# Context and quantised layers: rows normalised by ScalarE with scale and offset, largest values taken one sequence later

## Chip, cores and metric

The kernel runs on one core of one Trainium2 chip. The metric is the device time of one execution in microseconds (us). A core has five engines that run their own instruction queues in order and meet through semaphores: TensorE (PE; PEld is its weight load), VectorE (DVE), ScalarE (ACT), GpSimd (POOL), and SyncE (SP), whose queue here issues the DMA transfers between HBM and the on-chip memory (SBUF). Matrix products land in PSUM.

## The reference, cut to what matters

The model is two decoder blocks over x of shape (8, 256, 512): eight sequences of 256 rows with 512 features. Each sub-layer is added to its input and the sum is normalised per row. The change touches the second and third sub-layer.

```python
def _layernorm(x, axis=-1, eps=1e-05):
    m = jnp.mean(x, axis=axis, keepdims=True)
    v = jnp.var(x, axis=axis, keepdims=True)
    return (x - m) / jnp.sqrt(v + eps)

def _L0_xattn_ref(q, k, v):                       # q = x, k = v = context
    scaled = jnp.einsum('bsd,bse->bde', q, k) * (1.0 / jnp.sqrt(dk))
    attn = jax.nn.softmax(scaled, axis=1)
    return jnp.einsum('bde,bse->bsd', attn, v)

def _L0_ffn_ref(x, weight, weight_scale, bias):
    scale = jnp.maximum(jnp.max(jnp.abs(x)) / 448.0, 1e-07)     # one scale for all of x
    x_q = (x / scale).astype(jnp.float8_e4m3fn).astype(jnp.float32)
    return jnp.einsum('bsi,oi->bso', x_q, weight * weight_scale) + bias

x = _layernorm(x + _L0_attn_ref(x, ...))
x = _layernorm(x + _L0_xattn_ref(x, ctx_2048, ctx_2048))        # context layer
x = _layernorm(x + _L0_ffn_ref(x, ...))                         # quantised layer
```

The quantised layer needs the largest magnitude of its whole input, so it is gathered while the context layer produces that input, one value per partition and sequence (`abs_max`).

## The kernel before

Layers follow each other as blocks; a block ends when all engines have reached its end. The context layer (`context_layer`, L788) is followed by the preparation of weights (`prepare_attention`), then by the quantised layer (`quantized_layer`, L1077).

Both layers go through the eight sequences b = 0 to 7 one at a time; a sequence is two tiles of 128 rows x 512. Every compute engine runs the same order, written by `ahead_by_one`: step b is split(b+1), head(b), turn(b+1), tail(b-1). So while one sequence is in its middle part, the next one is being split and the previous one is being closed. Buffers of inputs come in pairs, chosen by b modulo 2. Steps 2 to 5 run in a loop of the engines' own (`Fori`), two steps per pass; SyncE's loop has two passes too.

Context layer, per sequence:

- split: ScalarE casts the context c to bf16 (`cx_cs_hi`, L889), VectorE casts x (`cx_qs_hi`, L932); GpSimd subtracts to get the remainders, first `cx_cs_lo` (L917), then `cx_qs_lo` (L919).
- turn: TensorE transposes c into `cx_vt_ps` (L859); ScalarE casts it (`cx_vt_hi`, L895), once TensorE's products of the sequence that used that buffer before are finished; VectorE makes the remainder (`cx_vt_lo`, L936).
- head: TensorE multiplies the scores `cx_s_ps` of four tiles, each product as three bf16 products (L129); for each tile VectorE takes the largest value (L942), ScalarE the exponential (`cx_prob`, L902) and the weighting (`cx_probs_hi`, L910), VectorE the remainder (`cx_probs_lo`, L952).
- tail: TensorE multiplies `cx_o_ps`; VectorE adds the residual (L959) and takes mean and variance (L51 to L56, `cx_var` L101); GpSimd raises the variance to the power -0.5 (`cx_rstd`, L923); VectorE waits for that, normalises the two tiles (L107: subtract the mean, multiply by rstd) and takes the largest magnitude (L963, counted by `max_done`).

TensorE's own order is head(b), turn(b+1), tail(b-1): the transposes for the next sequence stand ahead of the products of the previous one.

SyncE's queue in the steady state is, in this order: `load_next`: x (L834) and c (L836) of a sequence, two sequences ahead of the one whose split freed the buffer; then `finish`: wait for `max_done` of b, store the rows of b (L824), wait until they are stored; then reload the residual buffer with sequence b+2 (L840). With the indices of the code, the reload for b is followed by the loads of x and c of sequence b+4.

Quantised layer, per sequence: ScalarE makes three scalings of x (L1137 to L1139), VectorE rounds (L1152 to L1162), TensorE transposes and multiplies (L1190, L1198), ScalarE copies the transposed tile between the two (L1143). GpSimd adds the bias to the residual buffer `ff_res` as soon as its reload has landed (L1176, in head(b)), and behind that, in its queue, comes the power of the previous sequence (L1180, in tail(b-1)). VectorE closes as in the context layer. SyncE stores sequence b (L1106), waits until it is stored, and reloads `ff_res` with b+2 (L1119).

The last layer of the kernel already normalises by ScalarE: VectorE makes `mo_off` = -mean x rstd (L2374), and ScalarE computes x x rstd + `mo_off` (L2295).

Of the kernel before, what the change touches and what calls it, by code (L numbers as in the profile page):

```python
# [9 lines left out]
ALU = mybir.AluOpType  # L10
ACT = mybir.ActivationFunctionType
AX = mybir.AxisListType
# [91 lines left out]
def close_rows(dve, b, x, mv, rstd, rstd_ready, ln_done):  # L104
    dve.wait_ge(rstd_ready, b + 1)
    for i in range(NT):
        dve.tensor_scalar(x[:, i, :], x[:, i, :], mv[:, 0, i:i + 1], rstd[:, i:i + 1], ALU.subtract, ALU.mult).then_inc(ln_done, 1)  # L107


class Kept:  # L110
# [677 lines left out]
def context_layer(k, x_in, x_out, weights):  # L788
# [5 lines left out]
    with ExitStack() as local:  # L794
# [8 lines left out]
        prob, probs = sb("cx_prob", [P, KT, DM]), split_pairs("cx_probs", [P, KT, DM])  # L803
        top, neg_top, total, inv = (sb(f"cx_{x}", [P, KT]) for x in ("top", "neg_top", "total", "inv"))
        bn, mv, var, rstd = sb("cx_bn", [P, NT, 6]), sb("cx_mv", [P, 4, NT]), sb("cx_var", [P, NT]), sb("cx_rstd", [P, NT])
        (x_in0, x_in1, c_in0, c_in1, turned, vt_hi, vt_lo, c_hi, c_lo, q_hi, q_lo, scored, top_done, neg_done, exp_done, inv_done,
         p_hi, p_lo, out_done, ln_steps, o_read, var_ready, rstd_ready, ln_done, max_done, stored0, stored1, res_in0, res_in1) = (sem(x) for x in (
             "x_in0", "x_in1", "c_in0", "c_in1", "turned", "vt_hi", "vt_lo", "c_hi", "c_lo", "q_hi", "q_lo", "scored", "top_done", "neg_done", "exp_done",
# [7 lines left out]
        @block.sync  # L816
        def _(sp):
            def load(b, par):
                sp.dma_start(xq[par][:], rows(x_in, b)).then_inc(x_loaded[par], 16)
                sp.dma_start(cv[par][:], rows(ctx_rows, b)).then_inc(c_loaded[par], 16)  # L820

            def finish(b, n, par):
                sp.wait_ge(max_done, b + 1)
                sp.dma_start(rows(x_out, b), res[par][:]).then_inc(stored[par], 16)  # L824
                sp.wait_ge(stored[par], 16 * (n + 1))
            for par in range(2):
                load(par, par)
                sp.dma_start(res[par][:], rows(x_in, par)).then_inc(res_loaded[par], 16)
            weights.load(k, sp)

            def load_next(b, par):

                sp.wait_ge(q_lo, b + 1)
                sp.dma_start(xq[par][:], rows(x_in, b + 2)).then_inc(x_loaded[par], 16)  # L834
                sp.wait_ge(turned, b + 1)
                sp.dma_start(cv[par][:], rows(ctx_rows, b + 2)).then_inc(c_loaded[par], 16)  # L836

            def finish_and_reload(b, n, par):
                finish(b, n, par)
                sp.dma_start(res[par][:], rows(x_in, b + 2)).then_inc(res_loaded[par], 16)  # L840
            load_next(0, 0)
            with sp.Fori(0, B // 2 - 2) as i:
                for par in range(2):
                    load_next(2 * i + par + 1, 1 - par)
                    finish_and_reload(2 * i + par, i, par)
            load_next(B - 3, 1)
            for par in range(2):
                finish_and_reload(B - 4 + par, B // 2 - 2, par)
            for par in range(2):
                finish(B - 2 + par, B // 2 - 1, par)  # L850
# [33 lines left out]
        def _(act):  # L884
# [23 lines left out]
            def weigh(b, par, m):  # L908
                act.wait_ge(inv_done, KT * b + m + 1)
                act.activation(probs[par][0][:, m, :], prob[:, m, :], ACT.Copy, scale=inv[:, m:m + 1]).then_inc(p_hi, 1)  # L910
            ahead_by_one(act, split, turn, head, none)

        @block.gpsimd
        def _(pool):
            def split(b, n, par):
                pool.wait_ge(c_hi, b + 1)
                pool.tensor_tensor(cs[par][1][:], cv[par][:], cs[par][0][:], ALU.subtract).then_inc(c_lo, 1)  # L917
                pool.wait_ge(q_hi, b + 1)
                pool.tensor_tensor(qs[par][1][:], xq[par][:], qs[par][0][:], ALU.subtract).then_inc(q_lo, 1)  # L919

            def tail(b, n, par):
                pool.wait_ge(var_ready, b + 1)
                pool.tensor_tensor(rstd[:], var[:], k.neg_half[:, 0:NT], ALU.pow).then_inc(rstd_ready, 1)  # L923
            ahead_by_one(pool, split, none, none, tail)

        @block.vector
        def _(dve):
# [10 lines left out]
            def head(b, n, par):  # L938
                for m in range(KT + 2):
# [9 lines left out]
                    if 0 <= m - 2:  # L949
# [2 lines left out]
                        dve.scalar_tensor_tensor(probs[par][1][:, r, :], prob[:, r, :], inv[:, r:r + 1], probs[par][0][:, r, :],  # L952
                                                 ALU.mult, ALU.subtract).then_inc(p_lo, 1)

            def tail(b, n, par):
                x = res[par]
                dve.wait_ge(out_done, b + 1)
                dve.wait_ge(res_loaded[par], 16 * (n + 1))
                dve.tensor_tensor(x[:], o_ps[:].rearrange("p (i d) -> p i d", i=NT), x[:], ALU.add).then_inc(o_read, 1)  # L959
                dve.wait_ge(o_read, b + 1)  # L960
                close_layer(dve, b, x, bn, mv, var, rstd, ln_steps, var_ready, rstd_ready, ln_done)
                dve.wait_ge(ln_done, NT * (b + 1))
                dve.tensor_reduce(k.abs_max[:, b:b + 1] if isinstance(b, int) else k.abs_max[:, bass.ds(b, 1)], x[:], AX.XY, ALU.max,  # L963
                                  apply_absolute_value=True).then_inc(max_done, 1)
            ahead_by_one(dve, split, turn, head, tail)

# [108 lines left out]
def quantized_layer(k, x_in, x_out):  # L1077
# [6 lines left out]
    with ExitStack() as local:  # L1084
# [6 lines left out]
        coarse, fine = pairs("coarse", [P, NT, DM], FP8), sb("fine", [P, NT, DM])  # L1091
        diff, xq, xqt = sb("diff", [P, NT, DM]), sb("xq", [P, NT, DM], BF16), sb("xqt", [P, KT, L], BF16)
        bn, mv, var, rstd = sb("bn", [P, NT, 6]), sb("mv", [P, 4, NT]), sb("var", [P, NT]), sb("rstd", [P, NT])
        x_loaded, res_loaded, stored = ([sem(f"{y}{i}") for i in range(2)] for y in ("x_in", "res_in", "stored"))
        (scaled_done, coarse_done, fine_done, size_done, diff_done, picked, xq_done, biased, turned, xqt_done, out_done,
         summed, ln_steps, var_ready, rstd_ready, ln_done) = (sem(y) for y in (
# [35 lines left out]
        def _(act):  # L1132
# [8 lines left out]
            def head(b, n, par):  # L1141
                act.wait_ge(turned, b + 1)
                act.copy(xqt[:], qt_ps[:]).then_inc(xqt_done, 1)  # L1143
            ahead_by_one(act, split, none, head, none)

        @block.vector
        def _(dve):
# [16 lines left out]
            def tail(b, n, par):  # L1164
                dve.wait_ge(out_done, b + 1)
                dve.wait_ge(biased, b + 1)
                dve.tensor_tensor(res[par][:], o_ps[par][:], res[par][:], ALU.add).then_inc(summed, 1)
                dve.wait_ge(summed, b + 1)
                close_layer(dve, b, res[par], bn, mv, var, rstd, ln_steps, var_ready, rstd_ready, ln_done)
            ahead_by_one(dve, none, none, head, tail)  # L1170

        @block.gpsimd
        def _(pool):
            def head(b, n, par):
                pool.wait_ge(res_loaded[par], 16 * (n + 1))
                pool.tensor_tensor(res[par][:], res[par][:], row_of(k.b_ffn, NT), ALU.add).then_inc(biased, 1)  # L1176

            def tail(b, n, par):
                pool.wait_ge(var_ready, b + 1)
                pool.tensor_tensor(rstd[:], var[:], k.neg_half[:, 0:NT], ALU.pow).then_inc(rstd_ready, 1)  # L1180
            ahead_by_one(pool, none, none, head, tail)

# [1300 lines left out]
```

## Time and profile before

| | us |
|---|---|
| median of 3 runs | 2620.92 |
| lowest and highest run | 2619.57, 2623.13 |
| profiled execution | 2625.13 |
| its span | 2623.4 |
| VectorE busy in the span | 1765.6 (67%) |
| TensorE busy in the span | 2007.9 (77%) |
| ScalarE busy in the span | 1180.8 (45%) |

The profile comes from one execution. A row of the timeline gives the start, the duration, the engine, the line, the operation with its output and inputs, and in brackets the idle time before it and what ended that. Engines that end in q or ld are the queue or the weight load of that engine. A window's row gives what each engine was busy between two times.

### The profile page before, as it was taken

Reading aid. Unit: us, or ns where it says so; the run is one execution under the profiler, and the core shown is the slowest. Engines: PE = TensorE matmul, PEld = TensorE weight load, DVE = VectorE, ACT = ScalarE, POOL = GpSimd, SP = SyncE. Lnnn points to the kernel's source line nnn. Section 1 sums busy time; section 2 is a strip of 40 time slices with the busy share of each in tenths; the row PEclk is TensorE's granted clock in tenths of the full one; section 3 lists DMA queues with packets and bytes.
Section 4 is the critical chain, followed back from the end, with each engine's and each line's share of the span. In section 5 each row is a group of like instructions: output and inputs, shape, how many; then the busy total and the mean of one; then the engine's idle time right before and its main releaser. Section 6 shows DMA issues by size and latency. Waiting matters only on the chain. (4 is left out here: it accounts for less than half of the span.)

```text
span 2623.4 us, 52256 instructions
## 1 busy us (share of the span) xinstructions
PE 2007.9 (77%) x17755; PEld 1437.5 (55%) x17923; DVE 1765.6 (67%) x3502; ACT 1180.8 (45%) x2804; POOL 939.9 (36%) x825
## 2 busy tenths in 40 slices
PE   7899999999999999996773579999985221216991
PEld 6787878787887878784331245555552121113550
DVE  8557566565656575754686847787774899973446
ACT  6344434344443444442444237666662644422443
POOL 0244434443444444443221201111121456743444
PEclk9999999999999999997896789899997555557995
DMA  9100000000000000001432310000001234314335
GB/s 318 45 0 2 24 2 24 1 25 1 25 0 26 0 26 0 2 16 56 151 109 72 128 49 9 25 25 32 33 17 48 90 56 96 81 40 138 116 113 204
DMA packets 77613, 146.18 MB, mean 56 GB/s; under 512 B 7316, under 2 KB 16884, under 8 KB 77460
## 3 DMA queue, kind: packets, MB, share of 16 engines
q1 hardware_dynamic: 70164, 123.58, 14.8%
q0 software_dynamic: 7296, 20.49, 2.4%
q8 instruction: 104, 1.70, 0.3%
q14 instruction: 49, 0.40, 0.0%
HBM read 108.56 MB, written 35.49 MB: 55 GB/s over the span
## 5 line engine op out<-in xcount | busy, mean ns | idle before, releaser
L712 POOL TENSOR_TENSOR ys_lo<-y,ys_hi 128x256 bf16<-128x256 f32 x128 | 86.0, 672 | 622.4 <-ACT ys_hi L578 622.4
L129 PE MATMUL bc_ps<-xt_hi,win_hi 128*128 128x256 bf16 x1024 | 282.9, 276 | 15.0 <-issue 15.0
L129 PE MATMUL bc_ps<-xt_lo,win_hi 128*128 128x256 bf16 x1024 | 283.1, 276 | 0.7 <-issue 0.7
L129 PE MATMUL bc_ps<-xt_hi,win_lo 128*128 128x256 bf16 x1024 | 282.8, 276 | 0.0
L707 POOL TENSOR_TENSOR mixs_lo<-mix,mixs_hi 128x768 bf16<-128x768 f32 x128 | 212.0, 1657 | 93.4 <-ACT mixs_hi L573 93.4
L570 ACT ACTIVATE decay<-decay 128x768 f32<-128x768 f32 x128 | 108.3, 846 | 275.8 <-DVE decay L612 275.8
L599 DVE TENSOR_TENSOR xv_lo<-xz_ps,xv_hi 128x256 bf16<-128x256 f32 x128 | 54.3, 424 | 230.0 <-ACT th L568 230.0
L129 PE MATMUL xz_ps<-win_hi,xt_lo 128*128 (+1 forms) x1024 | 178.1, 219 | 0.0
L129 PE MATMUL xz_ps<-win_hi,xt_hi 128*128 (+1 forms) x1024 | 178.1, 219 | 0.0
L129 PE MATMUL xz_ps<-win_lo,xt_hi 128*128 (+1 forms) x1024 | 178.1, 219 | 0.0
L612 DVE SCALAR_TENSOR_TENSOR decay<-e_ps,run_col,far 128x256 f32<-128x256 f32 (+1 forms) x512 | 177.6, 410 | 0.3
L596 DVE TENSOR_TENSOR bc_lo<-bc_ps,bc_hi 128x512 bf16<-128x512 f32 x128 | 88.3, 690 | 131.7 <-ACT bc_hi L565 131.3
L567 ACT CAST xv_hi<-xz_ps 128x256 bf16<-128x256 f32 x128 | 47.7, 373 | 272.1 <-PE xz_ps L129 272.1
L1555 DVE TENSOR_REDUCE at_neg_top<-at_s_ps 128x2 f32<-128x512 f32 (+1 forms) x192 | 123.4, 685 | 59.7 <-PE at_s_ps L1401 59.0
L129 PE MATMUL xz_ps<-xt_hi,win_hi 128*128 128x256 bf16 x512 | 139.6, 273 | 1.8 <-DVE st L657 1.8
L129 PE MATMUL xz_ps<-xt_lo,win_hi 128*128 128x256 bf16 x512 | 139.6, 273 | 0.0
L129 PE MATMUL xz_ps<-xt_hi,win_lo 128*128 128x256 bf16 x512 | 139.6, 273 | 0.0
L620 DVE TENSOR_TENSOR mix<-g_ps,decay 128x768 f32<-128x768 f32 x128 | 122.5, 957 | 22.3 <-ACT decay L570 21.4
L1665 POOL TENSOR_TENSOR at_rms<-at_ms,neg_half 128x16 f32<-128x16 f32 x16 | 48.9, 3057 | 235.7 <-DVE at_ms L1591 235.7
L573 ACT CAST mixs_hi<-mix 128x768 bf16<-128x768 f32 x128 | 106.5, 832 | 51.7 <-DVE mix L620 50.7
L1491 ACT ACTIVATE at_prob_last<-at_s_ps,at_neg_top 128x256 f32<-128x256 f32 x256 | 118.6, 487 | 0.8
L129 PEld LDWEIGHTS bc_ps<-xt_hi,win_hi 128*128 (+1 forms) x1024 | 101.6, 99 | 28.7 <-issue 17.2
(454 smaller groups left out, 6546.9 us busy)
## 6 DMA issues: line engine op xcount, KB each, us to landing
pr_rows<-in_L_attn_W_in_dram SPq DMA_DIRECT2D x16, 1024.0 KB, 8.0
mo_y<-expert_rows SPq DMA_DIRECT2D x16, 512.0 KB, 4.9
pr_rows<-in_L_attn_W_out_dram SPq DMA_DIRECT2D x4, 1024.0 KB, 9.8
x_sb<-in_x_dram SPq DMA_DIRECT2D x8, 512.0 KB, 4.6
res<-in_x_dram SPq DMA_DIRECT2D x8, 512.0 KB, 3.7
x_scratch<-res SPq DMA_DIRECT2D x8, 512.0 KB, 2.8
cx_x<-x_scratch SPq DMA_DIRECT2D x8, 512.0 KB, 5.4
cx_c<-in_ctx_dram SPq DMA_DIRECT2D x8, 512.0 KB, 6.2
```

The source lines that it names most:

```text
L129: last = pe.matmul(out, lhs[i], rhs[j], start=start and n == 0, stop=stop and n == len(PARTS) - 1, skip_group_check=not check)
L570: act.activation(decay[:], decay[:], ACT.Exp, scale=-1.0).then_inc(decay_done, 1)
L573: act.copy(mixs[0][:], mix[:]).then_inc(mix_hi, 1)
L596: dve.tensor_tensor(bc[1][:], flat(bc_ps[:]), bc[0][:], ALU.subtract).then_inc(bc_lo, 1)
L599: dve.tensor_tensor(xv[par][1][:], flat(xz_ps[:, 0:L]), xv[par][0][:], ALU.subtract).then_inc(xv_lo, 1)
L612: last = dve.scalar_tensor_tensor(decay[:, h, lo:hi], e_ps[:, h * L + i * P:(h + 1) * L], r_s, k.far[:, 0:hi - lo], ALU.subtract, ALU.max)
L620: dve.tensor_tensor(mix[:], g_v[:, :, 0:EW], decay[:], ALU.mult).then_inc(mix_done, 1)
L707: pool.tensor_tensor(mixs[1][:], mix[:], mixs[0][:], ALU.subtract).then_inc(mix_lo, 1)
L712: pool.tensor_tensor(ys[1][:], y[:], ys[0][:], ALU.subtract).then_inc(y_lo, 1)
L1491: last = act.activation(prob[i][p % 4][:, h, r, :], ps[:, c0:c0 + w], ACT.Exp, bias=neg_top[p % 4][:, col], accum_out=total[r][par][:, p, ...
L1555: dve.tensor_reduce(neg_top[p % 4][:, 4 * i + 2 * h:4 * i + 2 * h + len(parts)], ps[:].rearrange("p (g c) -> p g c", c=w), AX.X, ALU.max, ...
L1665: pool.tensor_tensor(rms[:, half], ms[:, half], k.neg_half[:, 0:1].rearrange("p (i h) -> p i h", i=1).to_broadcast([P, NT, 8]), ALU.pow).t ...
```

## The change

In both layers the two normalising instructions leave VectorE. VectorE computes an offset, -mean x rstd, for the two tiles in one small instruction, and ScalarE applies scale and offset in a new tail. In the context layer the largest magnitude of a sequence is taken by VectorE one sequence later, between the variance and the offset; SyncE stores after the normalisation (`ln_done`) and waits for `max_done` ahead of the reload of the residual. GpSimd and VectorE wait, ahead of overwriting rstd and offset, until the normalisation of the sequence before is done.

```diff
+def offset(dve, b, mv, rstd, off, rstd_ready, ln_done, off_done):
+    dve.wait_ge(rstd_ready, b + 1)
+    dve.wait_ge(ln_done, NT * b)
+    dve.scalar_tensor_tensor(off[:], mv[:, 0, :], -1.0, rstd[:], ALU.mult, ALU.mult).then_inc(off_done, 1)
+
+def normalize(act, b, x, off, rstd, off_done, ln_done):
+    act.wait_ge(off_done, b + 1)
+    for i in range(NT):
+        act.activation(x[:, i, :], x[:, i, :], ACT.Identity, bias=off[:, i:i + 1], scale=rstd[:, i:i + 1]).then_inc(ln_done, 1)
...
 context_layer, SyncE:
             def finish(b, n, par):
-                sp.wait_ge(max_done, b + 1)
+                sp.wait_ge(ln_done, NT * (b + 1))
                 sp.dma_start(rows(x_out, b), res[par][:]).then_inc(stored[par], 16)
                 sp.wait_ge(stored[par], 16 * (n + 1))
...
             def finish_and_reload(b, n, par):
                 finish(b, n, par)
+                sp.wait_ge(max_done, b + 1)
                 sp.dma_start(res[par][:], rows(x_in, b + 2)).then_inc(res_loaded[par], 16)
 ScalarE:
-            ahead_by_one(act, split, turn, head, none)
+            def tail(b, n, par):
+                normalize(act, b, res[par], off, rstd, off_done, ln_done)
+            ahead_by_one(act, split, turn, head, tail)
 GpSimd:
             def tail(b, n, par):
                 pool.wait_ge(var_ready, b + 1)
+                pool.wait_ge(ln_done, NT * b)
                 pool.tensor_tensor(rstd[:], var[:], k.neg_half[:, 0:NT], ALU.pow).then_inc(rstd_ready, 1)
 VectorE:
+            def largest(b, par):
+                dve.wait_ge(ln_done, NT * (b + 1))
+                dve.tensor_reduce(k.abs_max[:, b:b + 1] ..., res[par][:], AX.XY, ALU.max,
+                                  apply_absolute_value=True).then_inc(max_done, 1)
...
-                close_layer(dve, b, x, bn, mv, var, rstd, ln_steps, var_ready, rstd_ready, ln_done)
-                dve.wait_ge(ln_done, NT * (b + 1))
-                dve.tensor_reduce(k.abs_max[:, b:b + 1] ..., x[:], AX.XY, ALU.max,
-                                  apply_absolute_value=True).then_inc(max_done, 1)
+                close_moments(dve, b, x, bn, mv, var, ln_steps, var_ready)
+                if not (isinstance(b, int) and b == 0):
+                    largest(b - 1, 1 - par)
+                offset(dve, b, mv, rstd, off, rstd_ready, ln_done, off_done)
             ahead_by_one(dve, split, turn, head, tail)
+            largest(B - 1, 1)
...
 quantized_layer, ScalarE:
-            ahead_by_one(act, split, none, head, none)
+            def tail(b, n, par):
+                normalize(act, b, res[par], off, rstd, off_done, ln_done)
+            ahead_by_one(act, split, none, head, tail)
 VectorE:
-                close_layer(dve, b, res[par], bn, mv, var, rstd, ln_steps, var_ready, rstd_ready, ln_done)
+                close_moments(dve, b, res[par], bn, mv, var, ln_steps, var_ready)
+                offset(dve, b, mv, rstd, off, rstd_ready, ln_done, off_done)
 GpSimd:
                 pool.wait_ge(var_ready, b + 1)
+                pool.wait_ge(ln_done, NT * b)
                 pool.tensor_tensor(rstd[:], var[:], k.neg_half[:, 0:NT], ALU.pow).then_inc(rstd_ready, 1)
```

## Rows read from the trace of the kernel before

**Rows 1.** Windows, context layer: from:to, length, busy time (instructions) per engine, clock, DMA.

```profile
1236.00:1400.20 164.20, 106.85 (x440) 48.35 (x448) 116.95 (x224) 59.16 (x112) 39.83 (x24) 0.83 0.38 132
```

**Rows 2.** Timeline of VectorE, end of step 1, context layer.

```profile
1284.29 0.17 DVE L101 TENSOR_SCALAR cx_var<-cx_mv 128x2 f32<-128x2 f32 x1
1285.26 2.79 DVE L107 TENSOR_SCALAR cx_res<-cx_res,cx_mv,cx_rstd 128x512 f32<-128x512 f32 x2 [0.80 <-POOL cx_rstd L923]
1288.09 1.22 DVE L963 TENSOR_REDUCE abs_max<-cx_res 128x1 f32<-128x1024 f32 x1
```

**Rows 3.** The same timeline: `cx_var` at the end of steps 2 and 6.

```profile
1301.64 0.17 DVE L101 TENSOR_SCALAR cx_var<-cx_mv 128x2 f32<-128x2 f32 x1
...
1370.93 0.17 DVE L101 TENSOR_SCALAR cx_var<-cx_mv 128x2 f32<-128x2 f32 x1
```

**Rows 4.** Timeline of GpSimd, beside rows 2.

```profile
1285.19 2.13 POOL L917 TENSOR_TENSOR cx_cs_lo<-cx_c,cx_cs_hi 128x1024 bf16<-128x1024 f32 x1
```

**Rows 5.** Timeline of ScalarE: first exponentials of steps 2 and 7, casts of landed c.

```profile
1290.83 0.69 ACT L902 ACTIVATE cx_prob<-cx_s_ps,cx_neg_top 128x512 f32<-128x512 f32 x1 [9.62 <-DVE cx_neg_top L944]
...
1299.30 1.04 ACT L889 CAST cx_cs_hi<-cx_c 128x1024 bf16<-128x1024 f32 x1 [1.69 <-DMA cx_c<-in_ctx_dram]
...
1318.01 1.05 ACT L889 CAST cx_cs_hi<-cx_c 128x1024 bf16<-128x1024 f32 x1 [3.11 <-DMA cx_c<-in_ctx_dram]
...
1351.08 1.05 ACT L889 CAST cx_cs_hi<-cx_c 128x1024 bf16<-128x1024 f32 x1 [1.43 <-DMA cx_c<-in_ctx_dram]
...
1374.98 0.69 ACT L902 ACTIVATE cx_prob<-cx_s_ps,cx_neg_top 128x512 f32<-128x512 f32 x1 [8.08 <-DVE cx_neg_top L944]
```

**Rows 6.** Timeline of SyncE's queue: a store, and three reloads.

```profile
1289.48 0.40 SPq L824 DMA_DIRECT2D x_scratch<-cx_res  x1
1292.45 0.38 SPq L840 DMA_DIRECT2D cx_res<-x_scratch  x1
...
1309.71 0.37 SPq L840 DMA_DIRECT2D cx_res<-x_scratch  x1
...
1344.45 0.37 SPq L840 DMA_DIRECT2D cx_res<-x_scratch  x1
```

**Rows 7.** Timelines of ScalarE and VectorE in step 1, where c was late.

```profile
1270.15 1.04 ACT L889 CAST cx_cs_hi<-cx_c 128x1024 bf16<-128x1024 f32 x1 [11.19 <-DMA cx_c<-in_ctx_dram]
1271.10 0.68 ACT L902 ACTIVATE cx_prob<-cx_s_ps,cx_neg_top 128x512 f32<-128x512 f32 x1
...
1279.25 1.01 ACT L895 CAST cx_vt_hi<-cx_vt_ps 128x1024 bf16<-128x1024 f32 x1 [1.94 <-PE cx_o_ps L129]
...
1274.72 1.75 DVE L952 SCALAR_TENSOR_TENSOR cx_probs_lo<-cx_prob,cx_inv,cx_probs_hi 128x512 bf16<-128x512 f32 x1
```

**Rows 8.** Timeline of the last layer: offset on VectorE, pair on ScalarE.

```profile
2612.55 0.15 DVE L2374 SCALAR_TENSOR_TENSOR mo_off<-mo_mv,mo_rstd 128x2 f32<-128x2 f32 x1
...
2612.73 1.52 ACT L2295 ACTIVATE mo_x<-mo_x,mo_off,mo_rstd 128x512 f32<-128x512 f32 x2 [2.54 <-DVE mo_off L2374]
```

**Rows 9.** Timelines of SyncE, GpSimd and VectorE in the quantised layer, one ring.

```profile
1443.31 0.40 SPq L1106 DMA_DIRECT2D x_scratch<-ff_res  x1
...
1454.34 0.41 SPq L1106 DMA_DIRECT2D x_scratch<-ff_res  x1
...
1449.97 2.35 POOL L1176 TENSOR_TENSOR ff_res<-ff_res,b_ffn 128x1024 f32<-128x1024 f32 x1 [7.88 <-DMA ff_res<-x_scratch]
1452.42 0.70 POOL L1180 TENSOR_TENSOR ff_rstd<-ff_var,neg_half 128x2 f32<-128x2 f32 x1
...
1453.16 1.00 DVE L107 TENSOR_SCALAR ff_res<-ff_res,ff_mv,ff_rstd 128x512 f32<-128x512 f32 x2 [0.82 <-POOL ff_rstd L1180]
```

**Rows 10.** Windows before and after the late c of step 1, and TensorE's next transposes.

```profile
1260.80:1270.10 9.30, 0.00 (x0) 0.00 (x0) 1.29 (x2) 0.00 (x0) 0.00 (x0) 0.75 0.71 209
1270.10:1276.00 5.90, 5.83 (x19) 3.15 (x20) 4.66 (x12) 5.51 (x12) 4.66 (x2) 0.52 0.11 42
...
1284.17 1.04 PE L859 MATMUL cx_vt_ps<-ident,cx_c 128*128 128x128 f32 x8
```

More of the change, by code:

```diff
@@ L805, in context_layer @@
         bn, mv, var, rstd = sb("cx_bn", [P, NT, 6]), sb("cx_mv", [P, 4, NT]), sb("cx_var", [P, NT]), sb("cx_rstd", [P, NT])
+        off, off_done = sb("cx_off", [P, NT]), sem("off_done")
         (x_in0, x_in1, c_in0, c_in1, turned, vt_hi, vt_lo, c_hi, c_lo, q_hi, q_lo, scored, top_done, neg_done, exp_done, inv_done,
@@ L953, in head @@
                                                  ALU.mult, ALU.subtract).then_inc(p_lo, 1)
+            def largest(b, par):
+                dve.wait_ge(ln_done, NT * (b + 1))
+                dve.tensor_reduce(k.abs_max[:, b:b + 1] if isinstance(b, int) else k.abs_max[:, bass.ds(b, 1)], res[par][:], AX.XY, ALU.max,
+                                  apply_absolute_value=True).then_inc(max_done, 1)
             def tail(b, n, par):
@@ L960, in tail @@
                 dve.wait_ge(o_read, b + 1)
-                close_layer(dve, b, x, bn, mv, var, rstd, ln_steps, var_ready, rstd_ready, ln_done)
-                dve.wait_ge(ln_done, NT * (b + 1))
-                dve.tensor_reduce(k.abs_max[:, b:b + 1] if isinstance(b, int) else k.abs_max[:, bass.ds(b, 1)], x[:], AX.XY, ALU.max,
-                                  apply_absolute_value=True).then_inc(max_done, 1)
+                close_moments(dve, b, x, bn, mv, var, ln_steps, var_ready)
+                if not (isinstance(b, int) and b == 0):
+                    largest(b - 1, 1 - par)
+                offset(dve, b, mv, rstd, off, rstd_ready, ln_done, off_done)
             ahead_by_one(dve, split, turn, head, tail)
+            largest(B - 1, 1)
 def prepare_attention(k, weights):
@@ L1093, in quantized_layer @@
         bn, mv, var, rstd = sb("bn", [P, NT, 6]), sb("mv", [P, 4, NT]), sb("var", [P, NT]), sb("rstd", [P, NT])
+        off, off_done = sb("off", [P, NT]), sem("off_done")
         x_loaded, res_loaded, stored = ([sem(f"{y}{i}") for i in range(2)] for y in ("x_in", "res_in", "stored"))
```

## The prediction

> **What bounds the kernel now.** I read the busy shares by slice first, then the two stages that the change touches: the context layer (1236 to 1400 us) and the quantised layer (1417 to 1519 us). The next stage starts only when the layer before it has ended, so what one of them gains or loses goes into the total in full. In the context layer VectorE is busy 117 of 164 us, TensorE 107 and ScalarE 59 [rows 1]. One turn of the loop is the distance between two of VectorE's `cx_var` instructions: 17.35 us for the first, 69.29 us for the next four (17.3 each) [rows 2, 3]. Inside a turn VectorE hardly idles; its longest gap is the 0.80 us for `cx_rstd` from GpSimd. So VectorE's order sets the turn, and the loads are early: ScalarE can convert c at 1299.30, 2.3 us before that turn's `cx_var`, while the sequence that it belongs to is split only some 5 us after `cx_var` (1284.29 to 1289.31 in the turn shown) [rows 2, 3, 5].
>
> What follows the variance is what is edited. After `cx_var` at V, VectorE waits until V+0.97, normalises two tiles in 2.79 us and takes the largest value in 1.22 us [rows 2]. 2.79 us is dear for two tiles: the quantised layer pays 1.00 us for the same pair [rows 9]. The reason is beside it: GpSimd's subtraction for `cx_cs_lo` runs from 1285.19 for 2.13 us, and VectorE's pair, started at 1285.26, ends just after it [rows 2, 4].
>
> In the quantised layer the period is 11.0 us (1443.31 to 1454.34), and it is a ring through four queues: store of b, reload of `ff_res`, GpSimd's bias addition on it, then, behind that on GpSimd, the power for sequence b+1, the normalisation, the next store. GpSimd sat idle for 7.88 us until the reload landed, and VectorE waited 0.82 us for `ff_rstd` [rows 9]. VectorE's work is shorter than this ring.
>
> **The change part by part, context layer.** Removed from VectorE's turn: the pair (2.79 us) and its wait. Added: the offset, 0.15 us, and ScalarE's pair, 1.52 us, starting 0.18 us after the offset starts; both are shown in the last layer, which already works this way [rows 8]. The largest value of b-1 moves into the wait for `cx_rstd`: it runs from V+0.17 to V+1.39, longer than the wait, so the offset starts at V+1.39.
>
> The new wait is on SyncE. The reload of `cx_res` now waits for `max_done` of b, which comes one turn later. SyncE is one queue in order, and behind that reload stand `load_next`'s x and c for sequence b+4. Sequence b+4 is split at the beginning of the very turn that follows. Where these loads had a turn of slack, they are now issued at its start: x and c for sequences 4 to 7 land late, in four turns.
>
> Price of such a turn. SyncE acts 0.17 us after the largest value is done (1288.09+1.22 to 1289.48), so the reload is issued at V+1.39+0.17 = V+1.56. From reload to the start of ScalarE's `cx_cs_hi` on the landed c it took 6.85 us (1292.45 to 1299.30), and 8.30 us in the turn where SyncE's loop jumps back (1309.71 to 1318.01); of four such landings the last took 6.6 us (1344.45 to 1351.08) [rows 5, 6]. What follows a late c has been measured in step 1, where ScalarE waited 11.19 us for it. From `cx_cs_hi` at 1270.15 to the next `cx_var` at 1284.29 it is 14.14 us [rows 2, 7]. In it, ScalarE must convert c before the first exponential (0.95 us); GpSimd's subtractions fall on VectorE's `cx_probs_lo` (one took 1.75 us); and TensorE, which turns c before it multiplies the last sequence, makes ScalarE wait 1.94 us at `cx_vt_hi`. TensorE did so at a granted 0.52 (the 1.2 GHz level) after 9.3 us without a matmul [rows 7, 10]. Its next transposes, which come behind all that one c lets it do, began 14.0 us after the late c (1284.17). In a turn of 22 us or more it then waits 8 us for the next c, so I take the same slow start. A late turn is then 1.56+6.85+14.14 = 22.55 us, one of them 24.00; four make 91.65 against 69.29: **+22.4 us**. ScalarE's pair is over at V+3.1 in such a turn, before c lands, so what is queued behind it loses nothing by it; the new waits for the earlier normalisation on VectorE and GpSimd ask for a pair that ended a turn ago.
>
> The turn before these (step 2; its loads are early) gains. rstd V+0.97, ScalarE's pair from V+1.15 to V+2.67, `cx_cs_hi` behind it, exponential at V+3.62. From the exponential to `cx_var` it was 10.81 us (1290.83 to 1301.64) [rows 2, 3, 5]. GpSimd's subtractions now lie under `cx_probs_lo`, which costs nothing to 1.0 us (1.75 less 0.75); I take 0.5. V to V is 14.93 instead of 17.35: **-2.4 us**; with the ends of that cost, -2.9 to -1.9. The last turn without loads (step 7) has its exponential at V+1.39+0.18+1.52 = V+3.09 instead of V+4.05 (1370.93 to 1374.98) [rows 3, 5]: **-1.0 us**. The last sequence's end is the same: the store follows ScalarE's pair at V+3.1 where it followed the largest value at V+3.2; the final largest value runs beside that store. Context layer: 22.4-2.4-1.0 = **+19.0 us**.
>
> The Trainium skill, "ScalarE: Activation LUTs", section Rules for kernel authors, sends plain additions and multiplications to VectorE and not to ScalarE. By that rule the move would lose 1.52-1.00 us per sequence in either layer, 4 us here; the row of this layer decides against it, since VectorE pays 2.79 us in this place. For the quantised layer rule and row point the same way.
>
> **Quantised layer.** The ring loses VectorE's pair (0.04 us of hand-over and 1.00) and gets the offset's hand-over and ScalarE's pair (0.04+0.18+1.52): +0.70 us a turn [rows 8, 9]. VectorE's saved time is no help, since VectorE is not what the ring waits for; it only meets the next wait earlier. ScalarE's queue behind the pair holds the three scalings of b+2, needed a turn later, so they stay covered. Sequence 0 pays 0.70, and 1 to 6 pay it once each through the ring: +4.9 us at sequence 6. Sequence 7 is limited by TensorE; its chain starts behind the offset of 5 rather than behind the pair, 1.5 us sooner, so it ends 6 x 0.70-1.5+0.70 = **+3.4 us**. Bounds: 0, if ring and hand-overs overlap, and 4.9.
>
> **The sum.** 19.0+3.4 = +22.4 us. The profiled execution took 2625.13 us (span 2623.4 and 1.7 around it) and would take 2647.5; it lies 4.2 us above the median of the runs, 2620.92, so the predicted median is 2643.3 us, slower by 0.85%.
>
> **The rivals.** (a) TensorE is not held back, or no longer ends last: a late turn is then limited by ScalarE and VectorE, 0.95+10.81+0.5 = 12.26 us after c instead of 14.14; four times 1.9 less: 2636 us. For it: the waiting time is 8 us, a little less than step 1's 9.3. Against: a row for such a wait shows the low clock at once [rows 10].
>
> (b) The store of the sequence before is now issued right behind the late c and shares the transfer time. Reload, x and c of 512 KB each took 6.85 us from the first issue, so one more between them is bounded by 0 and 2.3 us, a third of that; at 1.3 us in four turns: 2648.5 us. Against: the store is last in SyncE's queue. The Trainium skill, "DMA: Bandwidth & Descriptors", section Two DMAs through the same engine are not ordered, says that descriptors of one queue start in order on each DMA engine; by that the price would be nearer 0. No row here shows a store issued behind a load in flight.
>
> (c) Faster: the loads are hidden anyway. Then steps 2 to 6 each gain 2.4 us, step 7 1.0, and the quantised layer costs 3.4: 2611 us. It decides from the landing time. A turn of 1.56+L+12.26 us breaks even with 17.3 at L = 3.5 us, and the shortest of the four landings is 6.6. It would need the loads ahead of the new wait in SyncE's order, and the code has them behind it.
>
> (d) Nothing to be seen: the gains of step 2's kind and the late loads cancel. With L = 6.6, (a)'s 12.26 and no cost in the quantised layer the sum is still 4 x (20.4-17.3)-2.9-1.0 = +8.5 us, so this needs a second error.
>
> **How the numbers follow.** The forecast has 0.62, (a) 0.17, (b) 0.12, (c) 0.05, (d) 0.04. The forecast's own range, from landings of 6.6 to 8.3 us and the quantised layer's bounds, is 2638 to 2650. For 8 in 10 I take in (a) and (b): 2632 to 2651 us. A measurement of this kernel tells about 0.2%, 5 us, from no change. Forecast, (a) and (b) lie above that: slower 0.92 (with a part of (d)), same 0.03, faster 0.05.
>
> **What would show it.** SyncE's x and c of sequences 4 to 7 are issued within 2 us of the largest value of two sequences earlier, and VectorE's `cx_qs_hi` waits some 5 us for DMA in four turns. `cx_cs_hi` starts 8.4 us after `cx_var`. ScalarE's `cx_vt_hi` waits for TensorE, at a low granted clock. `cx_var` to `cx_var` is 14.9, then 22.5, 24, 22.5, 22.5, then 12.5 us. In the quantised layer SyncE's stores stand 11.7 us apart and VectorE idles before the offset. Late turns under 19 us, or no wait for DMA on VectorE, would show the prediction wrong; turns near 20.7 us would show (a).

## The result, and the profile after

The changed kernel takes 2645.01 us, the median of 6 runs (2640.39 to 2649.61). The kernel before takes 2624.13 us beside it (6 runs, 2619.57 to 2628.07). The ratio is 1.0086, 95% interval 1.0074 to 1.0098: slower by 19 to 26 us.

One profiled execution of each stands behind the following table: lengths of the stages, in us, read from the first instruction of each stage on the timelines. The third column is a second execution of the unchanged kernel.

| stage | before | after | before, again |
|---|---|---|---|
| all ahead of the context layer | 1236.26 | 1235.61 | 1237.20 |
| context layer | 164.03 | 184.09 | 163.22 |
| preparation | 16.98 | 16.98 | 16.97 |
| quantised layer | 102.01 | 108.90 | 105.45 |
| attention behind it | 506.98 | 497.56 | 504.01 |
| the two stages after that | 597.14 | 597.86 | 598.95 |
| span | 2623.4 | 2641.0 | 2625.8 |

The attention stage, which the change doesn't touch, is 497 to 508 us long in the profiles of this case. Spans of single executions can't be compared to better than that; stages can. The loss is the context layer's +20 us, and some of the quantised layer's.

The window of the context layer in the changed kernel answers to [rows 1]; its columns are the same.

```profile
1235.60:1419.70 184.10, 111.46 (x449) 52.60 (x449) 105.39 (x216) 71.01 (x128) 42.31 (x25) 0.78 0.35 118
```

VectorE is busy 11.6 us less than before (105.39 for 116.95) and ScalarE 11.9 us more, in a stage that is 20 us longer. The work went where it was sent; something else sets the turn. The timeline of SyncE's queue in the changed kernel (start, duration, engine, line, operation) shows the order behind one new wait:

```profile
1285.84 0.40 SPq L838 DMA_DIRECT2D x_scratch<-cx_res  x1
1299.32 0.38 SPq L855 DMA_DIRECT2D cx_res<-x_scratch  x1
1299.90 0.37 SPq L848 DMA_DIRECT2D cx_x<-x_scratch  x1
1300.37 0.42 SPq L850 DMA_DIRECT2D cx_c<-in_ctx_dram  x1
1301.06 0.40 SPq L838 DMA_DIRECT2D x_scratch<-cx_res  x1
...
1322.62 0.37 SPq L855 DMA_DIRECT2D cx_res<-x_scratch  x1
```

The store of a sequence goes out at 1285.84, and its reload only at 1299.32, 13.5 us later, where it was 3.0 us [rows 6]. In between SyncE stands at the wait for `max_done`. The loads of x and c are behind the reload, and the store of the next sequence goes out 0.69 us behind c (0.70, 0.68 and 0.51 in the next three turns). VectorE's timeline of the same turn, in the changed kernel:

```profile
1297.64 0.17 DVE L101 TENSOR_SCALAR cx_var<-cx_mv 128x2 f32<-128x2 f32 x1
1297.87 1.22 DVE L976 TENSOR_REDUCE abs_max<-cx_res 128x1024 f32 x1
1299.00 0.15 DVE L114 SCALAR_TENSOR_TENSOR cx_off<-cx_mv,cx_rstd 128x2 f32<-128x2 f32 x1
1305.58 0.69 DVE L951 CAST cx_qs_hi<-cx_x 128x1024 bf16<-128x1024 f32 x1 [6.42 <-DMA cx_x<-x_scratch]
...
1321.03 0.17 DVE L101 TENSOR_SCALAR cx_var<-cx_mv 128x2 f32<-128x2 f32 x1 [0.22 <-DVE cx_mv L56]
```

The largest value of the sequence before is done at 1299.09 and the reload starts 0.23 us later. VectorE then has nothing to do for 6.42 us until x has landed. From `cx_var` to `cx_var` it is 23.39 us; the seven distances of the layer are 14.66, 23.39, 24.45, 23.12, 23.70, 12.08 and 9.08 us, where before they were 17.35, 17.29, 17.45, 17.30, 17.25, 13.44 and 9.41. ScalarE's timeline shows the pair, the four casts of a late c, and the cast behind the first of them that waits for TensorE:

```profile
1299.19 1.52 ACT L120 ACTIVATE cx_res<-cx_res,cx_off,cx_rstd 128x512 f32<-128x512 f32 x2 [5.58 <-DVE cx_off L114]
1306.92 1.04 ACT L904 CAST cx_cs_hi<-cx_c 128x1024 bf16<-128x1024 f32 x1 [6.21 <-DMA cx_c<-in_ctx_dram]
...
1315.80 1.01 ACT L910 CAST cx_vt_hi<-cx_vt_ps 128x1024 bf16<-128x1024 f32 x1 [1.73 <-PE cx_o_ps L142]
...
1332.28 1.05 ACT L904 CAST cx_cs_hi<-cx_c 128x1024 bf16<-128x1024 f32 x1 [8.19 <-DMA cx_c<-in_ctx_dram]
...
1354.66 1.05 ACT L904 CAST cx_cs_hi<-cx_c 128x1024 bf16<-128x1024 f32 x1 [6.11 <-DMA cx_c<-in_ctx_dram]
...
1378.08 1.04 ACT L904 CAST cx_cs_hi<-cx_c 128x1024 bf16<-128x1024 f32 x1 [6.43 <-DMA cx_c<-in_ctx_dram]
```

The windows before and after that first late c, in the changed kernel (columns as in [rows 1]; the clock is the third number from the end), answer to [rows 10]:

```profile
1299.30:1306.90 7.60, 0.04 (x1) 0.05 (x1) 1.29 (x2) 1.41 (x2) 0.00 (x0) 0.67 0.71 242
1306.90:1313.00 6.10, 6.10 (x21) 3.35 (x22) 4.97 (x12) 5.67 (x12) 4.66 (x2) 0.57 0.12 45
```

TensorE is busy for 0.04 of 7.60 us, and then works at a granted 0.57, near the 1.2 GHz level; after the three other late c it is 0.67, 0.58 and 0.51.

One ring of the quantised layer in the changed kernel (timelines of SyncE, GpSimd, VectorE, ScalarE), as in [rows 9]:

```profile
1477.78 0.41 SPq L1132 DMA_DIRECT2D x_scratch<-ff_res  x1
...
1489.34 0.40 SPq L1132 DMA_DIRECT2D x_scratch<-ff_res  x1
...
1484.33 2.34 POOL L1206 TENSOR_TENSOR ff_res<-ff_res,b_ffn 128x1024 f32<-128x1024 f32 x1 [8.56 <-DMA ff_res<-x_scratch]
1486.62 0.70 POOL L1211 TENSOR_TENSOR ff_rstd<-ff_var,neg_half 128x2 f32<-128x2 f32 x1
...
1487.45 0.16 DVE L114 SCALAR_TENSOR_TENSOR ff_off<-ff_mv,ff_rstd 128x2 f32<-128x2 f32 x1 [3.25 <-POOL ff_rstd L1211]
...
1487.65 1.52 ACT L120 ACTIVATE ff_res<-ff_res,ff_off,ff_rstd 128x512 f32<-128x512 f32 x2 [4.67 <-DVE ff_off L114]
```

Stores stand 11.56 us apart. VectorE waits 3.25 us for the power, which stands on GpSimd behind the bias addition; before it waited 0.82 us [rows 9]. The time that VectorE saved became a longer wait.

### The profile page after: what moved, and what is told of

The parts are those of the page before. It is cut to its first block and busy times, and to the rows that moved or that the text cites. A ratio compares the mean times of both kernels' runs of the same rounds, so it can differ in the third digit from the quotient of the medians.

```text
span 2641.0 us, 52480 instructions
## 1 busy us (share of the span) xinstructions
PE 2013.4 (76%) x17923; PEld 1438.3 (54%) x17923; DVE 1741.6 (66%) x3486; ACT 1203.8 (46%) x2836; POOL 942.5 (36%) x825
## 3 DMA queue, kind: packets, MB, share of 16 engines
q0 software_dynamic: 7296, 20.49, 2.4%
## 5 line engine op out<-in xcount | busy, mean ns | idle before, releaser
L633 DVE TENSOR_TENSOR mix<-g_ps,decay 128x768 f32<-128x768 f32 x128 | 122.5, 957 | 22.4 <-ACT decay L583 21.4
L586 ACT CAST mixs_hi<-mix 128x768 bf16<-128x768 f32 x128 | 106.5, 832 | 51.7 <-DVE mix L633 50.7
```

The lines of the kernel that those rows point to most:

```text
L586: act.copy(mixs[0][:], mix[:]).then_inc(mix_hi, 1)
L633: dve.tensor_tensor(mix[:], g_v[:, :, 0:EW], decay[:], ALU.mult).then_inc(mix_done, 1)
```

## The experiments

Theory: the context layer loses because the reload, and behind it the loads of x and c, waits for a largest value that comes a turn later; the quantised layer loses the 0.7 us a turn by which ScalarE's pair ends later than VectorE's in the ring. Rivals: ScalarE's pair or the hand-overs through the offset cost the time themselves; the low clock of TensorE; the store behind c. Differences below are against the changed kernel, unless another is named.

| kernel | median, us | ratio to before, 95% | context | quantised |
|---|---|---|---|---|
| kernel before, again | 2627.5 (1 run) | | 163.2 | 105.5 |
| loads ahead of the wait | 2614.3 | 0.9968 (0.9956 to 0.9980) | 149.3 | 105.6 |
| the same, quantised layer of before | 2609.0 | 0.9946 (0.9927 to 0.9965) | 149.3 | 101.9 |
| quantised layer alone | 2626.0 | 1.0016 (1.0004 to 1.0028) | 161.2 | 108.6 |
| largest value in its own turn | 2631.4 | 1.0035 (1.0016 to 1.0053) | 165.3 | 108.8 |
| TensorE kept busy | 2651.3 (1 run) | | 182.2 | 108.1 |
| store behind the landed c | 2637.4 (1 run) | | 179.8 | 109.0 |
| loads ahead, power first | 2611.5 | 0.9958 (0.9939 to 0.9978) | 147.7 | 105.4 |
| loads ahead, bias after rounding | 2610.0 | 0.9945 (0.9918 to 0.9971) | 149.3 | 107.7 |
| the same, pair on VectorE | 2615.7 | 0.9958 (0.9944 to 0.9972) | 149.2 | 108.7 |

**The kernel before, again**, unedited.

> The kernel before, profiled a second time. It asks how far two executions of one kernel differ layer by layer. Between the two profiles the layers that the change does not touch differ too: attention took 507.0 us before and 497.6 after. If that is chance between executions, attention in this run lies some us away from 507.0 although nothing is changed; if it follows from the change, attention is 507 again within 1 us. Context layer 164.0 and quantised layer 102.0 us within 1 us (either theory); if the quantised layer's first turn is a matter of chance, up to 105.

Its third column above gives what differs between two executions of one kernel. The turns of the context layer repeat to 0.05 us. The first store of the quantised layer comes 28.90 us after the stage's start instead of 26.04. VectorE's timeline of that start, in this second execution, shows why:

```profile
1426.64 3.35 DVE L1159 SCALAR_TENSOR_TENSOR ff_diff<-ff_size,ff_diff 128x1024 f32<-128x1024 f32 x1
1430.03 3.25 DVE L1162 TENSOR_TENSOR ff_xq<-ff_diff,ff_fine 128x1024 bf16<-128x1024 f32 x1
```

For the next sequence each takes 1.22 to 1.23 us. GpSimd's first two bias additions run beside these two. Here GpSimd starts the first of them 0.07 us ahead of this `ff_diff`, and both stalls fall on the first sequence. In the first execution it started 0.26 us behind `ff_diff`, which took 1.23 us; `ff_xq` was held (3.25), and the second stall fell on the next sequence's `ff_fine` (2.62 us for 0.69). So nearly 3 us come and go here with no edit at all; the changed kernel's profile had the long form (29.41) as well. What moves the start of the bias addition was not followed.

**Loads ahead of the wait.** Context layer, SyncE: x and c of b+4 go in front of the store of b and of the wait for b's largest value, not behind them.

```diff
             load_next(0, 0)
+            load_next(1, 1)
...
-                    load_next(2 * i + par + 1, 1 - par)
+                    load_next(2 * i + par + 2, par)
                     finish_and_reload(2 * i + par, i, par)
-            load_next(B - 3, 1)
```

> The changed kernel, but SyncE loads x and c of the next sequence ahead of the reload that waits for the largest value: the loads of sequences 4 to 7 are issued a turn earlier, nothing else is moved. Late loads as the cause: no wait for DMA on VectorE in the loop, cx_var to cx_var falls from 23.1 to 24.5 us to the 14.7 us of step 2, context layer 149 to 151 us, whole kernel 2608 to 2616 us, faster than before. Rival, that ScalarE's pair ahead of the cast and the exponentials lengthens the turns: they stay above 20 us and the time within 5 us of the changed kernel's 2645.

The layer falls from 184.1 to 149.3 us, and the four late turns from 94.66 to 60.35 (15.24, 15.03, 15.05, 15.03; a little above the 14.7 expected). SyncE's queue, with the loads of sequence 4, and then ScalarE and VectorE in one of these turns:

```profile
1271.07 0.40 SPq L848 DMA_DIRECT2D cx_x<-x_scratch  x1
1271.57 0.41 SPq L850 DMA_DIRECT2D cx_c<-in_ctx_dram  x1
1281.84 0.40 SPq L838 DMA_DIRECT2D x_scratch<-cx_res  x1
1295.33 0.38 SPq L855 DMA_DIRECT2D cx_res<-x_scratch  x1
...
1310.42 1.52 ACT L120 ACTIVATE cx_res<-cx_res,cx_off,cx_rstd 128x512 f32<-128x512 f32 x2 [5.77 <-DVE cx_off L114]
1311.85 1.03 ACT L904 CAST cx_cs_hi<-cx_c 128x1024 bf16<-128x1024 f32 x1
...
1310.58 0.69 DVE L951 CAST cx_qs_hi<-cx_x 128x1024 bf16<-128x1024 f32 x1 [0.19 <-issue]
```

The loads go out 24 us ahead of the reload behind which they stood, and neither engine waits for a transfer. Offset, pair and the late largest value are all still there, and the layer is 14.8 us shorter than before the change. So these are not what cost the 20 us: the loads' place in SyncE's queue was the whole loss and more. In the turn shown GpSimd's two subtractions run from 1312.95 to 1317.61, beside VectorE's `cx_top`, which keeps its 0.69 us, and one `cx_probs_lo`, which takes 1.75 us for 0.75. The pair that they had held is gone from VectorE.

**The same with the quantised layer of before.**

> Context layer as in the run with the loads ahead (that ran at 2614), quantised layer as before the change. Ring theory: the quantised layer's turns are 10.9 us again instead of 11.6, so 3.5 to 4.5 us less: 2609 to 2612 us. Rival, that VectorE's relief in the quantised layer is worth something elsewhere: 2614 or more.

2609.0 us, against 2624.3 beside it, and the stores of the quantised layer stand 10.7 to 11.3 us apart again. It is the simplest of the kernels here that beat both the kernel before and the changed one.

**The quantised layer alone**, with the context layer of before.

> The kernel before with the quantised layer's part of the change alone. Ring theory: stores of the quantised layer 11.6 to 11.7 us apart instead of 10.9, that layer 105.5 to 106.5 us instead of 102.0, whole kernel +3 to +5 us. Rival, that the first turn's 2.7 us in the changed kernel's profile belong to the change too: 108 to 109 us, whole kernel +6 to +8. Rival, that VectorE's saved second per turn shortens the layer: under 102.

Slower by 1.0 to 7.3 us. The distances between stores are 11.68, 11.54, 11.92, 11.50, 11.36 and 11.30 us, those of the kernel before 11.03, 10.95, 11.33, 10.86, 10.61 and 10.73: 0.57 to 0.75 a turn. The profile's layer is 108.6 us and not 105.5 to 106.5, as its first store came in the long form (29.57 us); the medians differ by 3.4 us. The long form was seen without this change too (28.90), but it came in five of the six profiles with the layer as changed and in one of the three with it as before. Whether the change makes it more likely stays open.

**Largest value in its own turn.** Context layer, VectorE: the offset of b, then the largest value of b, as soon as ScalarE's pair is done.

```diff
-                if not (isinstance(b, int) and b == 0):
-                    largest(b - 1, 1 - par)
                 offset(dve, b, mv, rstd, off, rstd_ready, ln_done, off_done)
+                largest(b, par)
...
-            largest(B - 1, 1)
```

> The changed kernel, but the largest value is taken in its own sequence again, after ScalarE's pair; the normalisation stays on ScalarE. The reload then does not wait a turn. Late largest value as the cause of the loss: no wait for DMA on VectorE; largest value from V+2.7 to V+3.9 instead of V+3.8 to V+5.0, so cx_var to cx_var 16.0 to 16.8 us instead of 17.3, context layer 157 to 161 us, whole kernel 2618 to 2626. Rival, that the move to ScalarE causes the loss: turns above 20 us, time within 5 us of 2645.

The loads are early again and the layer takes 165.3 us. But its turns are 18.1 us and not the 16 to 16.8 expected, and its median lies above the 2618 to 2626 expected. VectorE and GpSimd in one of them:

```profile
1302.49 1.22 DVE L976 TENSOR_REDUCE abs_max<-cx_res 128x1024 f32 x1 [1.69 <-ACT cx_res L120]
1303.63 2.41 DVE L951 CAST cx_qs_hi<-cx_x 128x1024 bf16<-128x1024 f32 x1
...
1303.37 2.12 POOL L935 TENSOR_TENSOR cx_cs_lo<-cx_c,cx_cs_hi 128x1024 bf16<-128x1024 f32 x1 [2.86 <-ACT cx_cs_hi L904]
```

VectorE waits 1.69 us for the pair, about as expected. The miss is in the cast: GpSimd's `cx_cs_lo` starts 0.26 us ahead of it, and the cast takes 2.41 us instead of 0.69. What `cx_cs_lo` cost VectorE's pair before [rows 2, 4], it now costs the instruction that has come into that place.

**TensorE kept busy.** Before TensorE waits for c in steps 2 to 6, it multiplies 76 products that nobody reads. They are written to the buffer of the transposes, so the wait for `vt_lo` moves ahead of them.

```diff
+                pe.wait_ge(vt_lo, b)
+                if not (isinstance(b, int) and b < 3):
+                    for j in range(76):
+                        pe.matmul(vt_ps[:, 0:L], k.ident_b[:], k.far[:], ...)
                 pe.wait_ge(c_loaded[par], 16 * (n + 1))
-                pe.wait_ge(vt_lo, b)
```

> The changed kernel, with 76 products of 128x256 that nobody reads on TensorE ahead of its wait for a landed c, in turns 3 to 7. The step tested: TensorE starts slowly after its wait and ends last in a late turn. If so, granted clock 0.9 or more after the late c instead of 0.50 to 0.67, ScalarE's wait for TensorE at cx_vt_hi (1.0 to 2.0 us) gone, and steps 3 to 6 last 21 to 22.5 us instead of 23.1 to 24.5. Step 2, whose c is not late, pays for the idle products: 2 to 6 us longer than 14.7. Rival, that TensorE is not what the turn waits for: steps 3 to 6 unchanged within 0.5 us although the clock is high.

Windows of this kernel, before and after the first late c and after the second:

```profile
1304.20:1312.10 7.90, 6.80 (x63) 5.86 (x61) 1.68 (x4) 1.48 (x2) 0.00 (x0) 1.00 0.76 249
1312.10:1318.00 5.90, 5.85 (x31) 3.12 (x32) 4.39 (x11) 5.55 (x12) 4.66 (x2) 1.00 0.07 25
...
1335.60:1341.40 5.80, 5.55 (x17) 3.17 (x19) 4.68 (x13) 5.30 (x12) 4.60 (x2) 0.50 0.02 7
```

In three turns the products last until c is nearly there, the clock after c stays at 1.00 (2.4 GHz), and from `cx_cs_hi` to `cx_var` it takes 12.28, 12.09 and 12.10 us. In the second late turn the wait was longer, TensorE stood still for its last 3.8 us, the clock was 0.50 and it took 14.30 us. In the changed kernel the four were 14.11, 13.20, 13.94 and 14.22 us. Set against the mean of the three, 12.16 us, the low clock costs 1.0 to 2.1 us of such a turn, an estimated 6.8 in four; the second turn was never seen at the high clock. Three of the four turns came as expected and the one with the longer wait didn't. It isn't a remedy: the products also delay step 2 by 4.9 us.

**Store behind the landed c.** Context layer, SyncE: the store in these turns waits for GpSimd's subtraction on the landed c, which now counts for it (`c_lo`, from sequence 3 on).

```diff
-                sp.wait_ge(ln_done, NT * (b + 1))
+                sp.wait_ge(ln_done if isinstance(b, int) and b > B - 4 else c_lo, NT * (b + 1))
...
 GpSimd:
-                pool.tensor_tensor(cs[par][1][:], cv[par][:], cs[par][0][:], ALU.subtract).then_inc(c_lo, 1)
+                low = pool.tensor_tensor(cs[par][1][:], cv[par][:], cs[par][0][:], ALU.subtract)
+                if not (isinstance(b, int) and b < 3):
+                    low.then_inc(c_lo, NT)
```

> The changed kernel, but the store of a sequence is issued only when the late c has landed and been split, so it does not share the transfers with x and c. In the changed kernel the reload to the cast of c took 7.5, 9.7, 7.5 and 7.9 us where it took 6.9, 8.3, 6.7 and 6.6 before. Theory that the store behind the loads costs this: 6.6 to 6.9 and once 8.3 us again, steps 3 to 6 shorter by 0.7 to 1.4 us each. Rival, that the loads take longer for another reason (the two kinds of reads at once, or the place in the turn): no change within 0.3 us.

SyncE and ScalarE in the first late turn:

```profile
1296.50 0.38 SPq L855 DMA_DIRECT2D cx_res<-x_scratch  x1
...
1306.87 0.40 SPq L838 DMA_DIRECT2D x_scratch<-cx_res  x1
...
1303.38 1.04 ACT L904 CAST cx_cs_hi<-cx_c 128x1024 bf16<-128x1024 f32 x1 [5.49 <-DMA cx_c<-in_ctx_dram]
```

From reload to cast it is 6.88, 8.74, 6.79 and 6.91 us; in the changed kernel it was 7.60, 9.66, 7.51 and 7.90, and with TensorE kept busy, where the store stands beside the loads too, 7.83, 9.70, 7.55 and 8.11. The store beside the loads costs 3.35 us in four turns, 0.84 each, and the late turns come to 90.77 us. The single turns are 0.42 to 1.79 us shorter, not 0.7 to 1.4 as expected, since what follows c moved too: it took 14.21, 13.70, 12.87 and 14.17 us, and in the 6 us after c the granted clock was 0.55, 0.60, 0.74 and 0.53.

**Loads ahead, power first.** Quantised layer, GpSimd: the power of b is raised ahead of the bias addition of b+1, to take the bias out of the ring. The first two additions go to the start.

```diff
             def tail(b, n, par):
                 ...
                 pool.tensor_tensor(rstd[:], var[:], k.neg_half[:, 0:NT], ALU.pow).then_inc(rstd_ready, 1)
+                if not (isinstance(b, int) and (b == 0 or b == B - 1)):
+                    add_bias(b + 1, n + par, 1 - par)
```

> Context layer with the loads ahead; quantised layer as changed, but GpSimd computes the power of sequence b ahead of the bias addition of b+1 instead of behind it. It cuts the ring: the normalisation no longer stands behind a reload that stands behind the earlier normalisation. Ring theory: turns of 9.3 to 10.8 us instead of 11.6 (9.3 is VectorE's own work with its wait for rstd, more where GpSimd's bias addition blocks VectorE), quantised layer 95 to 103 us, kernel 2603 to 2611. Rival, that VectorE's or ScalarE's work bounds the turn: 11.4 us or more, kernel at 2614.

Stores stand 11.0 to 11.4 us apart, not 9.3 to 10.8, and the layer takes 105.4 us, not 95 to 103. GpSimd and VectorE:

```profile
1480.64 0.70 POOL L1216 TENSOR_TENSOR ff_rstd<-ff_var,neg_half 128x2 f32<-128x2 f32 x1 [8.09 <-DVE ff_var L101]
1481.31 2.34 POOL L1206 TENSOR_TENSOR ff_res<-ff_res,b_ffn 128x1024 f32<-128x1024 f32 x1
...
1481.37 2.29 DVE L114 SCALAR_TENSOR_TENSOR ff_off<-ff_mv,ff_rstd 128x2 f32<-128x2 f32 x1 [0.81 <-POOL ff_rstd L1216]
```

The wait for the power is 0.81 us instead of 3.25, but the offset, 0.16 us of work on 128x2 values, takes 2.29 us: it starts 0.06 us after the bias addition and ends with it.

**Loads ahead, bias after rounding.** The bias addition also waits until VectorE's two short roundings are done.

```diff
+                    if not (isinstance(b, int) and b == B - 2):
+                        pool.wait_ge(fine_done, 2 * (b + 3))
                     add_bias(b + 1, n + par, 1 - par)
```

> This is e5_power_first, and GpSimd's bias addition also waits until VectorE has done the two short roundings (ff_fine, ff_diff). Lock theory: in e5 the offset took 2.2 to 2.3 us instead of 0.16 because the bias addition ran beside it, and VectorE, busy 9.9 of 11.1 us, set the turn. So the offset is back at 0.16 us, stores stand 8.9 to 9.4 us apart, the layer is 12 to 15 us shorter than e5's 105.4, and the median is 2596 to 2600 us. Rival: the ring of store, reload and bias, or TensorE, stands at 11 us as well, and then the stores stay 10.3 to 11.1 us apart and the median is 2606 to 2611.

The offset is back at 0.16 us, and yet the stores stand 11.1 to 11.6 us apart, but for the first distance (9.37) and the last (13.10). VectorE and GpSimd:

```profile
1472.31 1.23 DVE L1185 TENSOR_TENSOR ff_diff<-ff_diff,ff_fine 128x1024 f32<-128x1024 f32 x1
1473.64 3.19 DVE L1188 SCALAR_TENSOR_TENSOR ff_diff<-ff_size,ff_diff 128x1024 f32<-128x1024 f32 x1
...
1472.35 3.39 POOL L1206 TENSOR_TENSOR ff_res<-ff_res,b_ffn 128x1024 f32<-128x1024 f32 x1 [1.80 <-DVE ff_diff L1182]
```

Now it is the second instruction on `ff_diff` that takes 3.19 us instead of 1.23: the bias addition lasts to 1475.74, and it ends 1.09 us after that. The bias addition itself takes 3.39 for 2.34; one of VectorE's ran when it began. The lock theory's number missed, since the stall didn't go but moved. The rival's median fits, but not its reasons: GpSimd waits for VectorE's rounding (1.80 us) and not for a reload, and TensorE waits 3.58 us for VectorE's `ff_xq` in that turn, while VectorE is busy for 20.49 of 23.00 us (1463 to 1486). What would hold the turn with the stall gone stays open.

The Trainium skill, "SBUF — State Buffer", section Who interferes with whom, says that VectorE and GpSimd take turns at a shared pair of ports for whole instructions, that casts and `tensor_scalar` can enter fast modes that need the pair, that VectorE's instructions with two inputs in SBUF contend with a GpSimd instruction that reads SBUF, and that `tensor_reduce` doesn't contend. The traces agree: the cast 2.41 for 0.69 us, the offset 2.29 for 0.16, `ff_diff` 3.19 for 1.23, none of them over before GpSimd's instruction; and where `cx_cs_lo` began inside `abs_max` (1303.37, the kernel with the largest value in its own turn), both kept their usual 2.12 and 1.22 us.

**The same, pair on VectorE.** The quantised layer normalises with VectorE's `close_layer` as before the change, with the two edits on GpSimd.

> The same two edits on GpSimd's order (power first, bias after the roundings), but in the quantised layer VectorE normalises the pair itself, as before the change; the context layer is that of e1. If VectorE sets the turn there, its pair of 1.00 us in place of the offset's 0.16 makes every turn some 0.85 us longer than in e9 (9.7 to 10.3 us between stores, 5 to 7 us in all): 2602 to 2606 us. Rival: the ring through the store and the reload still sets it, where VectorE's pair is 0.66 us a turn shorter than ScalarE's: 4 us below e9.

In the four middle turns the stores stand 11.73 us apart, against 11.28 in the kernel above: 0.45 us dearer, in the direction of the first theory (VectorE sets the turn, and its pair is dearer than the offset), at half the size. The first and the last distance, 9.80 and 13.78 us, lie 0.43 and 0.68 us above those of that kernel too. In these two profiles, with this order of GpSimd's work, ScalarE's pair is the cheaper one; in that of the changed kernel VectorE's was. The medians, 2615.7 and 2610.0 us, don't settle it, as their ratios to the kernel before have overlapping intervals; the 2602 to 2606 us that were expected did not come.

## Why the prediction was right, and where it missed

The forecast, 2643.3 us, stands beside 2645.0. That the two lie within 2 us is in part luck. The forecast added +22.4 us to a base of 2620.92, and the kernel before took 2624.13 beside the changed one, so the measured difference of medians is +20.9. By stages it is +20.1 in the context layer and, against the unchanged kernel's execution with an equally late first store, +3.5 in the quantised layer: +23.5. Against the other execution the quantised layer lost 6.9. Inside each layer terms that were off cancel each other.

**The late turns.** The mechanism is as forecast: SyncE's wait, the loads behind it, four turns at the landing of c. Loads ahead of the wait show it by taking it away. The size was +22.4 and is 94.66-69.29 = +25.4. The term that was mis-sized is the landing: 28.85 us were taken from reload to cast in four turns, 32.67 were measured. The prediction knew the possible cause, put it into rival (b), and held it off because the store is last in the queue. That step failed: with the store moved away the landings sum to 29.32, so 3.35 of the 3.8 us are the store's share. The bounds of 0 to 2.3 us a turn held it. The prediction also worked out, from the Trainium skill's rule that descriptors of one queue start in order ("DMA: Bandwidth & Descriptors", section Two DMAs through the same engine are not ordered), that the price would be nearer 0. The measured 0.84 us doesn't bear that out; here a load was slowed by a store issued 0.5 to 0.7 us behind it.

After c, 4 x 14.14 = 56.6 us were taken and 55.5 measured. TensorE's low clock and the wait at `cx_vt_hi` came as forecast (1.73, 1.00, 1.75 and 2.03 us), and the stretch after c is the shorter the higher the clock behind it: 13.2 us at 0.67, 12.87 at 0.74 with the store moved, 12.1 to 12.3 at 1.00. Rival (a), a turn without that wait, was not what happened; its 12.26 us is what the three turns with TensorE kept at 2.4 GHz measured.

**Step 2** gained 2.7 us where 2.4 were taken, **step 7** 1.4 where 1.0 was. The stretch up to the first `cx_var`, the last distance and what follows it, all taken as equal, are 0.66, 0.33 and 0.27 us shorter. Together that gives back 1.9 us of the 3.0 by which the late turns missed, so the layer's sum is 1.1 us off. The largest of the small ones is not the change's: the stretch up to the first `cx_var` took 48.03 and 47.19 us in the two executions of the unchanged kernel, and 47.37 in the changed one. The others were not followed.

**Quantised layer.** The ring as the cause is as forecast, the terms are not. The forecast's +3.4 us is 0.70 up to the first store, 4.2 in the six distances between stores and -1.5 from the last of these to the end. Measured against the second execution of the unchanged kernel these are 0.51, 3.20 and -0.26, so that the sum, 3.45, agrees by luck. The distances grew by 0.57 to 0.76 us against the first execution and by 0.30 to 0.72 against the second. The term that was mis-sized most is the gain at the end. From the store of sequence 6 to the layer's end it took 10.3 to 10.5 us in the three profiles with the layer as before and 9.4 to 10.0 in the six with the layer as changed, a gain of 0.3 to 1.1 us and not 1.5. The layer alone cost 3.4 us in the medians (2626.0 less 2622.6), within its wide interval the +3.4 of the forecast. What the prediction had not seen is that the first store varies by 3 us between executions, and a part of the loss may lie there.

**Rival (c)**, loads hidden and 2611 us, named its own condition: the loads would have to stand ahead of the new wait. Put there, they gave 2614.3 us.

## What to carry to other kernels

When an instruction on an in-order queue gets a later wait, price everything that stands behind it before anything that the edit saves: here two prefetches with no need of the new event lost their whole slack, and a reordering of three lines that put them in front turned 0.9% slower into 0.3% faster. An instruction that takes 2.8 us for 1.0 us of work beside GpSimd is stalled, not slow; moving it away or reordering GpSimd helped here only where what came into its place could run beside GpSimd. Judge an edit of some microseconds by the stage that it touches, and look at a second execution of the unchanged kernel before explaining a stage's first turn.

## What the runs showed that had not been expected

The stall between VectorE and GpSimd followed the order of work through four instructions: the pair in the kernel before (2.79 for 1.00 us), the cast (2.41 for 0.69), the offset (2.29 for 0.16) and `ff_diff` (3.19 for 1.23). A store of 512 KB issued 0.5 to 0.7 us behind a load of that size made the load land 0.84 us later on the mean. The attention stage, with no edit, was between 497.4 and 508.2 us long in twelve profiles.
